# Second stage of a three-stage kernel: the first norm's moments taken for a group of four batches at once, the projection's weights asked for first

## The chip, the cores and the metric

The kernel runs on one NeuronCore of a Trainium2 chip. Its engines are TensorE (PE, with its weight loads PEld), VectorE (DVE), ScalarE (ACT), GpSimd (POOL) and SyncE (SP), which issues most DMAs. The metric is the device time of one launch in microseconds (us). In the runs shown the kernel before took 1683.54 to 1693.14 us, median 1690.3 us of three.

## The reference

Sixteen batches of 128 tokens with 512 features go through a cross attention over 2048 context rows, then a self attention with 16 heads, then a mixture of 32 experts with a shared feed-forward part. Each of the three is added to its input after a layer norm. Cut to the part around the change:

```python
def _layernorm(x, axis=-1, eps=1e-05):
    m = jnp.mean(x, axis=axis, keepdims=True)
    v = jnp.var(x, axis=axis, keepdims=True)
    return (x - m) / jnp.sqrt(v + eps)

x = x + xattn(_layernorm(x), ctx_1024, ...)
x = x + attn(_layernorm(x), Wq, Wk, Wv)        # 16 heads of 32, scores / sqrt(512), softmax
x = x + ffn(_layernorm(x), Wg, W1, W2, W3, Ws1, Ws2, Ws3)

def ffn(x, ...):
    scores = softmax(x @ Wg)                   # 32 experts, the four best of each token
    y = scatter_add over experts of swiglu(x[tok], W1[e], W2[e], W3[e]) * w
    z = swiglu(x, Ws1, Ws3, Ws2)               # the shared part
    return y + z
```

## The kernel before

Three blocks run one after the other with a barrier between them: cross attention, then self attention with routing and the shared feed-forward part, then the experts. The change is in the second block, `self_attention_and_routing`, alone.

Every product is split: an operand is rounded to a high part (ScalarE copies it, functions named `..._high`), the rest is its low part (VectorE subtracts, functions named `..._low`), and three matmuls make one product (`product`). So each tile between two products goes from TensorE over ScalarE and VectorE back to TensorE.

The second block works in four groups of four batches, `G = 4`. The first three groups are a hardware loop, the last stands alone. In each group TensorE projects keys (`project_k`), values (`project_v`) and queries, computes the attention of the four batches, and turns the second norm's rows (`xn_second`); the shared feed-forward part follows in four chunks of 128 hidden features, `shared_up`, and then `shared_down` for the four batches. Between them stand the first norm's transposes of the next group, `turn_normed(g + 1, n)`. Every engine takes its instructions strictly in the order in which its part of the block is written, and waits on semaphores (`Tally`); nothing reorders them. So the order around the change is written by hand, once for each engine.

The first norm of a batch goes over three engines. VectorE takes the moments (`bn_stats`, L1232, and `bn_aggr`, L1235), GpSimd the inverse spread (`inverse_spread`: an add at L1044 and a power at L1047), VectorE the norm into `xn_first` (L1243), TensorE turns it (L1469), ScalarE and VectorE split it into `xnT_hi` and `xnT_lo`. The tiles for the moments hold one batch, so each batch goes through the whole of this before the next one starts:

```python
def norm(g, n, x=x):
    moments(g, n, x)
    normed(g, n, x)
```

The next group's x is loaded into the first half of the probabilities' space (`x_next`, L1005) once the last probabilities are turned. In the tail of a group VectorE's order is: the inner part of hidden chunk 0 (`shared_inner`, L1379 and L1381, and the low part of the chunk), the routing (`choose`), chunk 1, norm 0 of the next group, the placing of the chosen pairs (`place`, L1342 on), chunk 2, norm 1, chunk 3, then norms 2 and 3 between the shared outputs. ScalarE takes for each chunk the gate (L1163) and the chunk's high part (L1166), and after all four the high parts of the next group's turned rows. `shared_down` of the first batches begins with the first three chunks (`early`) and waits for the low part of chunk 2.

At the block's start SP loads x and three constants, waits for GpSimd's `setup`, writes seven blocks of empty rows (L970 to L978), and then loads the attention's and the shared part's weights in six pieces of 1024 KB (`pieces`, L982) through two staging buffers. A buffer is loaded again when the piece in it has its high part (`weight_high`, ScalarE) and its low part (`weight_low`, VectorE). GpSimd zeroes the second pair of spread keys (`zero_spread`, L1053) ahead of its first inverse spread.

## Time and profile before

| what | us |
|---|---|
| median of three runs (1683.54 to 1693.14) | 1690.3 |
| the profiled execution | 1693.53 |
| its span | 1691.7 |
| first block, up to 680 us of the span | 680 |
| second block, 680 to 1210 | 530 |
| third block, from 1210 | 482 |

The profile is of one execution. Its rows give a start, a busy time, the engine, the line of the code, the operation, the tile written and the tiles read, and in square brackets the idle time of the engine ahead of it with what ended it. Over the whole span TensorE is busy 1498.0 us (89%), VectorE 1091.9 (65%), ScalarE 917.4 (54%) and GpSimd 474.5 (28%). In the second block alone, 680 to 1210 us, TensorE is busy 459.96 of 530 us, VectorE 259.50, ScalarE 182.48 and GpSimd 103.34, at a mean granted TensorE clock of 0.93. The DMA engines are busy 0.17 of it.

### The profile page before, as it was taken

Reading aid. Unit: us, or ns where it says so; the run is one execution under the profiler, and the core shown is the slowest. Engines: PE = TensorE matmul, PEld = TensorE weight load, DVE = VectorE, ACT = ScalarE, POOL = GpSimd, SP = SyncE. Lnnn points to the kernel's source line nnn. Section 1 sums busy time; section 2 is a strip of 40 time slices with the busy share of each in tenths; the row PEclk is TensorE's granted clock in tenths of the full one; section 3 lists DMA queues with packets and bytes.
Section 4 is the critical chain, followed back from the end, with each engine's and each line's share of the span. In section 5 each row is a group of like instructions: output and inputs, shape, how many; then the busy total and the mean of one; then the engine's idle time right before and its main releaser. Section 6 shows DMA issues by size and latency. Waiting matters only on the chain. (4 is left out here: it accounts for less than half of the span.)

```text
span 1691.7 us, 25814 instructions
## 1 busy us (share of the span) xinstructions
PE 1498.0 (89%) x7276; PEld 1212.8 (72%) x7276; DVE 1091.9 (65%) x1679; ACT 917.4 (54%) x1590; POOL 474.5 (28%) x424
## 2 busy tenths in 40 slices
PE   3899999999999998399899899899399999999674
PEld 2677777777777776278688688688278887787563
DVE  5788888788887883455445445445267777676564
ACT  5676776777776773243243243253156666666453
POOL 0111111212111110200320320310535666666333
PEclk9899999999999999599899899999689999999887
DMA  7766676666677761621021021110479999999776
GB/s 237 247 230 225 228 233 223 227 212 224 226 228 230 238 221 59 210 57 45 25 56 43 25 56 43 33 49 20 158 223 268 263 266 257 273 265 257 216 247 205
DMA packets 101759, 298.14 MB, mean 176 GB/s; under 512 B 16881, under 2 KB 34290, under 8 KB 94546
## 3 DMA queue, kind: packets, MB, share of 16 engines
q1 hardware_dynamic: 81714, 255.06, 44.4%
q0 software_dynamic: 20000, 42.55, 12.0%
q8 instruction: 19, 0.31, 0.1%
q14 instruction: 26, 0.21, 0.0%
HBM read 254.77 MB, written 34.41 MB: 171 GB/s over the span
## 5 line engine op out<-in xcount | busy, mean ns | idle before, releaser
L506 DVE TENSOR_TENSOR xa_ctx_lo<-xa_raw,xa_ctx_hi 128x1024 fp32r<-128x1024 f32 x256 | 338.6, 1347 | 61.5 <-ACT xa_ctx_hi L358 60.4
L358 ACT ACTIVATE xa_ctx_hi<-xa_raw 128x1024 fp32r<-128x1024 f32 x256 | 265.7, 1059 | 143.7 <-DMA xa_raw<-ctx_cols 66.6
L2012 DVE TENSOR_TENSOR ex_w_lo<-ex_w_raw,ex_w_hi 128x1024 fp32r<-128x1024 f32 (+1 forms) x96 | 169.7, 1770 | 83.7 <-ACT ex_w_hi L1883 82.2
L81 PE MATMUL ex_up<-ex_w_hi,ex_xT_hi 128*128 128x512 f32 x320 | 140.6, 439 | 31.7 <-DVE ex_w_lo L2012 29.2
L1883 ACT ACTIVATE ex_w_hi<-ex_w_raw 128x1024 fp32r<-128x1024 f32 (+1 forms) x96 | 143.3, 1496 | 44.3 <-DMA ex_w_raw<-W_expert 44.3
L1832 POOL DMA_INDIRECT out<-ex_y,ex_near_pair x64 | 125.8, 1965 | 117.9 <-ACT ex_y L1917 61.1
L308 POOL TENSOR_TENSOR xa_var_eps<-xa_mean_var,xa_eps_pow 128x1 f32<-128x1 f32 x16 | 3.0, 190 | 472.0 <-DVE xa_mean_var L525 472.0
L82 PE MATMUL ex_up<-ex_w_lo,ex_xT_hi 128*128 128x512 f32 x320 | 132.9, 415 | 0.0
L83 PE MATMUL ex_up<-ex_w_hi,ex_xT_lo 128*128 128x512 f32 x320 | 132.6, 414 | 0.0
L81 PE MATMUL xa_scores<-xa_ctx_hi,xa_cw_hi 128*128 128x512 f32 x256 | 102.8, 401 | 6.3 <-DVE xa_cw_lo L506 6.3
L81 PE MATMUL xa_summed<-xa_ctx_hi,xa_probsT_hi 128*128 128x512 f32 x256 | 106.9, 418 | 0.3
L1044 POOL TENSOR_TENSOR sa_var_eps<-sa_mean_var,sa_eps_pow 128x1 f32<-128x1 f32 x32 | 6.1, 190 | 345.5 <-DVE sa_mean_var L1235 345.5
L83 PE MATMUL xa_summed<-xa_ctx_hi,xa_probsT_lo 128*128 128x512 f32 x256 | 100.8, 394 | 0.0
L82 PE MATMUL xa_scores<-xa_ctx_lo,xa_cw_hi 128*128 128x512 f32 x256 | 100.8, 394 | 0.0
L82 PE MATMUL xa_summed<-xa_ctx_lo,xa_probsT_hi 128*128 128x512 f32 x256 | 100.6, 393 | 0.0
L83 PE MATMUL xa_scores<-xa_ctx_hi,xa_cw_lo 128*128 128x512 f32 x256 | 100.5, 392 | 0.0
L81 PEld LDWEIGHTS ex_up<-ex_w_hi,ex_xT_hi 128*128 128x128 f32 x320 | 64.2, 201 | 47.6 <-issue 35.4
L2012 DVE TENSOR_TENSOR ex_xT_lo<-ex_turn,ex_xT_hi 128x512 fp32r<-128x512 f32 x81 | 55.5, 686 | 52.7 <-ACT ex_xT_hi L1883 52.6
L1125 ACT ACTIVATE sa_probs<-sa_scores,sa_neg_max 128x128 f32<-128x128 f32 x256 | 72.5, 387 | 23.6 <-DVE sa_neg_max L1258 23.4
L1829 POOL DMA_INDIRECT ex_xg<-normed_rows,ex_near_pair x64 | 75.8, 1184 | 21.9 <-issue 19.2
L1917 ACT ACTIVATE ex_y<-ex_down,ex_near_pair 128x512 f32<-128x512 f32 x64 | 44.0, 688 | 63.7 <-PE ex_down L83 63.7
L83 PEld LDWEIGHTS ex_up<-ex_w_hi,ex_xT_lo 128*128 128x128 f32 x320 | 64.1, 200 | 16.1
(299 smaller groups left out, 3870.2 us busy)
## 6 DMA issues: line engine op xcount, KB each, us to landing
ex_w_raw<-W_expert SPq DMA_DIRECT2D x50, 1536.0 KB, 8.4
xa_raw<-ctx_cols SPq DMA_DIRECT2D x128, 512.0 KB, 4.7
xa_raw<-ctx_rows SPq DMA_DIRECT2D x128, 512.0 KB, 4.5
out<-sa_acc SPq DMA_DIRECT2D x18, 256.0 KB, 2.0
xa_x_in<-x SPq DMA_DIRECT2D x16, 256.0 KB, 5.5
xa_raw<-W_lT SPq DMA_DIRECT2D x8, 512.0 KB, 4.5
x_rows<-xa_x SPq DMA_DIRECT2D x16, 256.0 KB, 4.9
normed_rows<-sa_xn_second SPq DMA_DIRECT2D x16, 256.0 KB, 2.0
```

Source lines behind the costliest of these rows:

```text
L81: nc.tensor.matmul(out, sh, mh, start=first, stop=False)
L82: nc.tensor.matmul(out, sh, ml, start=False, stop=False)
L83: return nc.tensor.matmul(out, sl, mh, start=False, stop=last)
L358: return nc.scalar.activation(out, src, ACT.Copy)
L506: return V.tensor_tensor(out, raw, hi.bitcast(F32), ALU.subtract)
L1044: nc.gpsimd.tensor_tensor(var_eps[:], mean_var[:, 1:2], eps_pow[:, 0:1], ALU.add).then_inc(rstd_steps.sem, 1)
L1125: last = nc.scalar.activation(probs[:, h, :], S[:, c, r * P:(r + 1) * P], ACT.Exp, bias=neg_max[:, h:h + 1])
L1829: pool.indirect_dma_start(xg[:, u, :], None, normed, bass.IndirectOffsetOnAxis(ap=pairs, axis=0)).then_inc(gathered[u], 16)
L1832: pool.indirect_dma_start(out, bass.IndirectOffsetOnAxis(ap=pairs, axis=0), y[:, u, :], None, compute_op=ALU.add).then_inc(added, 16)
L1883: return nc.scalar.activation(out, src, ACT.Copy)
L1917: nc.scalar.activation(y[:, u, :], down[u % 2][:], ACT.Copy, scale=weight).then_inc(y_done.sem, 1)
L2012: return V.tensor_tensor(out, raw, hi.bitcast(F32), ALU.subtract)
```

## The change

All four batches of a group have their moments in one go, with tiles that hold four batches, and GpSimd makes one inverse spread of four columns (`first_inverse_spread`). The four norms follow one by one (`first_norm`). The second norm, whose batches come one at a time out of the attention, keeps its steps, with columns of the same tiles.

In a group's tail the moments of the next group now stand ahead of hidden chunk 0, norms 0 and 1 together between chunk 1 and the placing, and norms 2 and 3 together behind chunk 3. A chunk's inner part and its low part are now two functions (`shared_inner`, `hidden_low`), as are its gate and its high part on ScalarE (`shared_gate`, `hidden_high`), so that batch 0's turned rows are split between the two halves of chunk 3.

At the block's start the first two pieces of the weights are asked for ahead of SP's wait for the setup. ScalarE takes the first piece ahead of batch 0, VectorE waits for the constants only after the first norm, and GpSimd makes the inverse spread ahead of its zeroing.

```diff
-            for n, (src, _, _) in enumerate(pieces):
-                if n >= 2:
-                    sp.wait_ge(w_lo, n)
-                sp.dma_start(stage[n % 2], src).then_inc(w_landed[n % 2], 16)
+            def load_weights(n):
+                if n >= 2:
+                    sp.wait_ge(w_lo, n)
+                sp.dma_start(stage[n % 2], pieces[n][0]).then_inc(w_landed[n % 2], 16)
+
+            load_weights(0)
+            load_weights(1)
             sp.wait_ge(setup, 1)
...
+            for n in range(2, NW):
+                load_weights(n)
...
+            def first_inverse_spread(g):
+                pool.wait_ge(first_moments.sem, first_moments.value(g, 2 * G))
                 pool.nop(nofuse=True)
+                nc.gpsimd.tensor_tensor(var_eps[:], mean_var[:, :, 1], eps_pow[:, 0:1].to_broadcast([P, G]), ALU.add).then_inc(first_rstd.sem, 1)
+                pool.wait_ge(first_rstd.sem, first_rstd.value(g, 1))
                 pool.nop(nofuse=True)
+                nc.gpsimd.tensor_tensor(rstd[:], var_eps[:], eps_pow[:, 1:2].to_broadcast([P, G]), ALU.pow).then_inc(first_rstd.sem, 1)
...
+            first_inverse_spread(0)
             zero_spread(0)
-            for n in range(G):
-                inverse_spread(0, n)
 
             def step(g, more):
                 for j in range(G):
-                    inverse_spread(g, G + j)
-                if more:
-                    for n in range(G):
-                        inverse_spread(g + 1, n)
+                    inverse_spread(g, j)
+                if more:
+                    first_inverse_spread(g + 1)
                     zero_spread(g + 1)
...
+            weight_high(0)
             normed_high(0, 0)
-            weight_high(0)
...
-                for c in range(1, CF):
+                for c in range(1, CF - 1):
                     shared_gate(g, c)
-                if more:
-                    for n in range(G - 1):
-                        normed_high(g + 1, n)
+                    hidden_high(g, c)
+                shared_gate(g, CF - 1)
+                if more:
+                    normed_high(g + 1, 0)
+                hidden_high(g, CF - 1)
+                if more:
+                    normed_high(g + 1, 1)
+                    normed_high(g + 1, 2)
                     move_x(g, 0)
...
+            def group_moments(g, x=x):
+                dve.wait_ge(x_landed.sem, x_landed.value(g, 16))
+                for j in range(G):
+                    V.bn_stats(stats[:, j, :], x[:, j, :]).then_inc(first_moments.sem, 1)
+                dve.wait_ge(first_moments.sem, first_moments.value(g, G))
                 dve.nop(nofuse=True)
+                for j in range(G):
+                    V.bn_aggr(mean_var[:, j, :], stats[:, j, :]).then_inc(first_moments.sem, 1)
+
+            def first_norm(g, j, x=x):
+                dve.wait_ge(first_rstd.sem, first_rstd.value(g, 2))
+                dve.wait_ge(turned.sem, turned.value(g, j - 1 if j >= 2 else 0))
+                V.tensor_scalar(xn_first[:, j % 2, :], x[:, j, :], mean_var[:, j, 0:1], rstd[:, j:j + 1], ALU.subtract, ALU.mult)\
+                    .then_inc(first_normed.sem, 1)
...
-            dve.wait_ge(const_landed, 16 * 3)
-            dve.wait_ge(setup, 1)
...
-            norm(0, 0)
+            group_moments(0)
             dve.wait_ge(w_hi, 1)
             low(flat(wg[1][:]), flat(wg_raw[:]), flat(wg[0][:])).then_inc(w_lo, 1)
-            norm(0, 1)
+            first_norm(0, 0)
+            first_norm(0, 1)
+            weight_low(0)
             normed_low(0, 0)
-            weight_low(0)
-            norm(0, 2)
+            first_norm(0, 2)
             normed_low(0, 1)
+            first_norm(0, 3)
             weight_low(1)
-            norm(0, 3)
...
+                if more:
+                    group_moments(g + 1, x_next)
                 shared_inner(g, 0)
+                hidden_low(g, 0)
                 choose(g)
                 shared_inner(g, 1)
-                if more:
-                    norm(g + 1, 0, x_next)
+                hidden_low(g, 1)
+                if more:
+                    first_norm(g + 1, 0, x_next)
+                    first_norm(g + 1, 1, x_next)
                 place(g)
                 shared_inner(g, 2)
-                if more:
-                    norm(g + 1, 1, x_next)
+                hidden_low(g, 2)
                 shared_inner(g, 3)
                 if more:
                     normed_low(g + 1, 0)
-                    norm(g + 1, 2, x_next)
+                hidden_low(g, 3)
+                if more:
+                    first_norm(g + 1, 2, x_next)
+                    first_norm(g + 1, 3, x_next)
                     normed_low(g + 1, 1)
                 shared_out(g, 0)
                 if more:
-                    norm(g + 1, 3, x_next)
                     normed_low(g + 1, 2)
```

SP's order at the block's start, before:

```order
L965 DMA sa_x<-x_rows 128x4x512
...
L967 DMA sa_wg_raw<-W_g 128x128
L970 DMA pair_of_slot<-sa_empty_near 128x128
L972 DMA pair_of_slot<-sa_acc 96x512
L974 DMA pair_of_slot<-sa_acc 1x256
...
L982 DMA sa_probs<-W_qkT 128x2048
L982 DMA sa_probsT<-W_qkT 128x2048
L982 DMA sa_probs<-W_vT 128x2048
```

SP's order at the same place in the changed kernel:

```order
L969 DMA sa_x<-x_rows 128x4x512
...
L971 DMA sa_wg_raw<-W_g 128x128
L976 DMA sa_probs<-W_qkT 128x2048
L976 DMA sa_probsT<-W_qkT 128x2048
L981 DMA pair_of_slot<-sa_empty_near 128x128
L983 DMA pair_of_slot<-sa_acc 96x512
L985 DMA pair_of_slot<-sa_acc 1x256
...
L976 DMA sa_probs<-W_vT 128x2048
```

The two pieces of `W_qkT`, the query's and key's weights, moved from behind the stores of empty rows to right behind the constants.

VectorE's order in a group's tail, in the loop, before. `sa_hT` and `sa_hT_lo` are the hidden chunk and its low part, `sa_probs` is where the next group's x lies, `sa_exp_sum` is the first row of the placing:

```order
L1224 TENSOR_TENSOR sa_xnT_lo<-sa_turn,sa_xnT_hi 128x4x128
L1379 SCALAR_TENSOR_TENSOR sa_hT<-sa_gate,sa_scores 128x512
...
L1224 TENSOR_TENSOR sa_hT_lo<-sa_hT,sa_hT_hi 128x512
...
L1379 SCALAR_TENSOR_TENSOR sa_hT<-sa_gate,sa_scores 128x512
...
L1224 TENSOR_TENSOR sa_hT_lo<-sa_hT,sa_hT_hi 128x512
...
L1232 BN_STATS sa_stats<-sa_probs 128x6
...
L1235 BN_AGGR sa_mean_var<-sa_stats 128x2
...
L1243 TENSOR_SCALAR sa_xn_first<-sa_probs,sa_mean_var,sa_rstd 128x512
...
L1343 TENSOR_REDUCE sa_exp_sum<-sa_shifted 128x4
...
L1379 SCALAR_TENSOR_TENSOR sa_hT<-sa_gate,sa_scores 128x512
```

VectorE's order there in the changed kernel:

```order
L1247 TENSOR_TENSOR sa_xnT_lo<-sa_turn,sa_xnT_hi 128x4x128
...
L1252 BN_STATS sa_stats<-sa_probs 128x6 x4
...
L1256 BN_AGGR sa_mean_var<-sa_stats 128x2 x4
L1407 SCALAR_TENSOR_TENSOR sa_hT<-sa_gate,sa_scores 128x512
...
L1407 SCALAR_TENSOR_TENSOR sa_hT<-sa_gate,sa_scores 128x512
...
L1247 TENSOR_TENSOR sa_hT_lo<-sa_hT,sa_hT_hi 128x512
...
L1261 TENSOR_SCALAR sa_xn_first<-sa_probs,sa_mean_var,sa_rstd 128x512 x2
...
L1371 TENSOR_REDUCE sa_exp_sum<-sa_shifted 128x4
...
L1407 SCALAR_TENSOR_TENSOR sa_hT<-sa_gate,sa_scores 128x512
```

The moments of the next group's batches stand ahead of the first chunk's inner part, four in a row, where one stood behind the second chunk; two norms stand ahead of the placing where there was one.

The end of the same tail on VectorE, from the low part of chunk 2 on, before:

```order
L1224 TENSOR_TENSOR sa_hT_lo<-sa_hT,sa_hT_hi 128x512
L1232 BN_STATS sa_stats<-sa_probs 128x6
...
L1235 BN_AGGR sa_mean_var<-sa_stats 128x2
...
L1243 TENSOR_SCALAR sa_xn_first<-sa_probs,sa_mean_var,sa_rstd 128x512
L1379 SCALAR_TENSOR_TENSOR sa_hT<-sa_gate,sa_scores 128x512
...
L1381 SCALAR_TENSOR_TENSOR sa_hT<-sa_hT,sa_scores 128x512
...
L1224 TENSOR_TENSOR sa_hT_lo<-sa_hT,sa_hT_hi 128x512
L1224 TENSOR_TENSOR sa_xnT_lo<-sa_turn,sa_xnT_hi 128x4x128
L1232 BN_STATS sa_stats<-sa_probs 128x6
...
L1235 BN_AGGR sa_mean_var<-sa_stats 128x2
...
L1243 TENSOR_SCALAR sa_xn_first<-sa_probs,sa_mean_var,sa_rstd 128x512
```

The same end of the tail in the changed kernel:

```order
L1247 TENSOR_TENSOR sa_hT_lo<-sa_hT,sa_hT_hi 128x512
L1407 SCALAR_TENSOR_TENSOR sa_hT<-sa_gate,sa_scores 128x512
...
L1409 SCALAR_TENSOR_TENSOR sa_hT<-sa_hT,sa_scores 128x512
L1247 TENSOR_TENSOR sa_xnT_lo<-sa_turn,sa_xnT_hi 128x4x128
...
L1247 TENSOR_TENSOR sa_hT_lo<-sa_hT,sa_hT_hi 128x512
...
L1261 TENSOR_SCALAR sa_xn_first<-sa_probs,sa_mean_var,sa_rstd 128x512
...
L1247 TENSOR_TENSOR sa_xnT_lo<-sa_turn,sa_xnT_hi 128x4x128
L1420 TENSOR_TENSOR sa_acc<-sa_work,sa_x 128x512
```

Norm 1 with its moments left its place between chunks 2 and 3, the turned rows of batch 0 are split ahead of chunk 3's low part, and norms 2 and 3 follow it without moments of their own.

## Rows read from the trace of the kernel before

**Rows 1.** Waits of TensorE, 675 to 1160: us in total, times, longest.

```profile
PE sa_turn L1469 <- DVE sa_xn_first L1243: 47.2, 10, 14.6
```

**Rows 2.** TensorE's timeline, first turn: start, us, engine, line, tiles, [idle <-releaser].

```profile
809.91 0.60 PE L1469 MATMUL sa_turn<-sa_ident,sa_xn_first 128*128 128x128 f32 x4
814.64 1.11 PE L1469 MATMUL sa_turn<-sa_ident,sa_xn_first 128*128 128x128 f32 x4 [4.13 <-DVE sa_xn_first L1243]
...
822.51 0.60 PE L1469 MATMUL sa_turn<-sa_ident,sa_xn_first 128*128 128x128 f32 x4
822.86 0.48 PE L81 MATMUL sa_work<-sa_ws_hi,sa_hT_hi 128*128 128x512 f32 x1
...
826.11 0.65 PE L1469 MATMUL sa_turn<-sa_ident,sa_xn_first 128*128 128x128 f32 x4 [2.30 <-DVE sa_xn_first L1243]
...
830.95 0.39 PE L81 MATMUL sa_work<-sa_ws_hi,sa_hT_hi 128*128 128x512 f32 x1
...
833.75 0.39 PE L81 MATMUL sa_scores<-sa_xnT_hi,sa_wqk_hi 128*128 128x512 f32 x1
```

**Rows 3.** Windows: stretch, us, PE, PEld, DVE, ACT, POOL, PEclk, DMA, GB/s.

```profile
815.00:820.00 5.00, 5.00 (x15) 4.03 (x14) 3.01 (x7) 1.60 (x3) 0.74 (x2) 0.50 0.00 0
```

**Rows 4.** VectorE's timeline, first turn.

```profile
792.93 0.69 DVE L1379 SCALAR_TENSOR_TENSOR sa_hT<-sa_gate,sa_scores 128x512 f32<-128x512 f32 x1 [4.30 <-ACT sa_gate L1163]
...
803.32 0.69 DVE L1232 BATCH_NORM_STATS2 sa_stats<-sa_probs 128x6 f32<-128x512 f32 x1
...
805.45 0.55 DVE L1243 TENSOR_SCALAR sa_xn_first<-sa_probs,sa_mean_var,sa_rstd 128x512 f32<-128x512 f32 x1 [1.16 <-POOL sa_rstd L1047]
805.91 0.28 DVE L1343 TENSOR_REDUCE sa_exp_sum<-sa_shifted 128x4 f32<-128x128 f32 x1
...
809.23 0.68 DVE L1379 SCALAR_TENSOR_TENSOR sa_hT<-sa_gate,sa_scores 128x512 f32<-128x512 f32 x1
...
811.33 0.69 DVE L1224 TENSOR_TENSOR sa_hT_lo<-sa_hT,sa_hT_hi 128x512 fp32r<-128x512 f32 x1 [0.70 <-ACT sa_hT_hi L1086]
```

**Rows 5.** SyncE's timeline, first turn.

```profile
778.89 0.42 SPq L1005 DMA_DIRECT2D sa_probs<-x_rows  x1
```

**Rows 6.** DMA issues, 770 to 800: count, KB each, median us to landing.

```profile
sa_probs<-x_rows SPq DMA_DIRECT2D x1, 1024.0 KB, 5.9
```

**Rows 7.** TensorE's timeline, third turn.

```profile
1060.32 0.60 PE L1469 MATMUL sa_turn<-sa_ident,sa_xn_first 128*128 128x128 f32 x4
...
1083.23 0.39 PE L81 MATMUL sa_scores<-sa_xnT_hi,sa_wqk_hi 128*128 128x512 f32 x1
```

**Rows 8.** SyncE's timeline, start of the second block.

```profile
676.55 0.40 SPq L965 DMA_DIRECT2D sa_x<-x_rows  x1
...
685.43 0.57 SPq L982 DMA_DIRECT2D sa_probs<-W_qkT  x1
```

**Rows 9.** DMA issues, 655 to 735.

```profile
sa_probsT<-W_s SPq DMA_DIRECT2D x2, 1024.0 KB, 5.8
sa_x<-x_rows SPq DMA_DIRECT2D x1, 1024.0 KB, 5.7
sa_probs<-W_qkT SPq DMA_DIRECT2D x1, 1024.0 KB, 6.7
sa_probsT<-W_qkT SPq DMA_DIRECT2D x1, 1024.0 KB, 8.5
```

**Rows 10.** ScalarE's timeline, start of the second block.

```profile
694.62 1.91 ACT L1086 ACTIVATE sa_wqk_hi<-sa_probsT 128x2048 fp32r<-128x2048 f32 x1
```

**Rows 11.** VectorE's timeline, start of the second block.

```profile
699.40 2.28 DVE L1224 TENSOR_TENSOR sa_wqk_lo<-sa_probsT,sa_wqk_hi 128x2048 fp32r<-128x2048 f32 x1
...
720.74 2.29 DVE L1224 TENSOR_TENSOR sa_ws_lo<-sa_probsT,sa_ws_hi 128x2048 fp32r<-128x2048 f32 x1 [1.35 <-ACT sa_ws_hi L1086]
```

**Rows 12.** TensorE's timeline, start of the second block.

```profile
706.84 0.79 PE L81 MATMUL sa_scores<-sa_xnT_hi,sa_wqk_hi 128*128 128x512 f32 x1 [1.49 <-DVE sa_xnT_lo L1224]
...
726.17 0.47 PE L81 MATMUL sa_work<-sa_wv_hi,sa_xnT_hi 128*128 128x512 f32 x1 [0.47 <-DVE sa_v L1395]
```

More of the change, by code:

```diff
@@ L841, in self_attention_and_routing @@
         xnT_lo = m.sb("xnT_lo", [P, KD, G * P], F32R)
-        stats = m.sb("stats", [P, 6])
-        mean_var = m.sb("mean_var", [P, 2])
-        var_eps = m.sb("var_eps", [P, 1])
-        rstd = m.sb("rstd", [P, 1])
+        stats = m.sb("stats", [P, G, 6])
+        mean_var = m.sb("mean_var", [P, G, 2])
+        var_eps = m.sb("var_eps", [P, G])
+        rstd = m.sb("rstd", [P, G])
         q_hi, q_lo = xnT_hi, xnT_lo
@@ L898, in self_attention_and_routing @@
         x_moved = m.tally("x_moved", G, 1)
-        norm_steps = m.tally("norm_steps", 3 * 2 * G)
-        rstd_steps = m.tally("rstd_steps", 2 * 2 * G)
+        first_moments = m.tally("first_moments", 2 * G)
+        first_rstd = m.tally("first_rstd", 2)
+        first_normed = m.tally("first_normed", G)
+        norm_steps = m.tally("norm_steps", 3 * G)
+        rstd_steps = m.tally("rstd_steps", 2 * G)
         turned = m.tally("turned", 2 * G, 1)
@@ L1005, in step @@
                         sp.dma_start(x_next, x1_in[bass.ds(g * G + G, G)].rearrange("b p d -> p b d")).then_inc(x_landed.sem, 16)
-                    sp.wait_ge(norm_steps.sem, norm_steps.value(g, 3 * (G + j) + 3))
+                    sp.wait_ge(norm_steps.sem, norm_steps.value(g, 3 * j + 3))
                     sp.dma_start(normed_out[bass.ds((g * G + j) * P, P), :], xn_second[:, j % 2, :]).then_inc(normed_stored[j % 2].sem, 16)
@@ L1224, in low @@
                 return V.tensor_tensor(out, raw, hi.bitcast(F32), ALU.subtract)
-            def moments(g, n, x=x):
-                j = n % G
-                if n == 0:
-                    dve.wait_ge(x_landed.sem, x_landed.value(g, 16))
-                if n >= G:
-                    dve.wait_ge(mix_steps.sem, mix_steps.value(g, 6 * j + 6))
-                V.bn_stats(stats[:], x[:, j, :]).then_inc(norm_steps.sem, 1)
-                dve.wait_ge(norm_steps.sem, norm_steps.value(g, 3 * n + 1))
-                dve.nop(nofuse=True)
-                V.bn_aggr(mean_var[:], stats[:]).then_inc(norm_steps.sem, 1)
@@ new lines, in first_norm, with moments @@
+            def first_norm(g, j, x=x):
[3 more added lines that the diff above has]
+                    .then_inc(first_normed.sem, 1)
+            def moments(g, j):
+                dve.wait_ge(mix_steps.sem, mix_steps.value(g, 6 * j + 6))
+                V.bn_stats(stats[:, j, :], x[:, j, :]).then_inc(norm_steps.sem, 1)
+                dve.wait_ge(norm_steps.sem, norm_steps.value(g, 3 * j + 1))
+                dve.nop(nofuse=True)
+                V.bn_aggr(mean_var[:, j, :], stats[:, j, :]).then_inc(norm_steps.sem, 1)
@@ L1244, in normed, with second_norm @@
+            def second_norm(g, j):
+                dve.wait_ge(rstd_steps.sem, rstd_steps.value(g, 2 * j + 2))
+                dve.wait_ge(turned.sem, turned.value(g, G + j - 1 if j >= 2 else 0))
+                dve.wait_ge(normed_stored[j % 2].sem, normed_stored[j % 2].value(g, 16 * (j // 2)))
+                V.tensor_scalar(xn_second[:, j % 2, :], x[:, j, :], mean_var[:, j, 0:1], rstd[:, j:j + 1], ALU.subtract, ALU.mult)\
                     .then_inc(norm_steps.sem, 1)
-            def norm(g, n, x=x):
-                moments(g, n, x)
-                normed(g, n, x)
@@ L1416, in step @@
                         mix_out(g, j - 1)
-                        moments(g, G + j - 1)
+                        moments(g, j - 1)
                     if j + 1 < G:
@@ L1420, in step @@
                     if j:
-                        normed(g, G + j - 1)
+                        second_norm(g, j - 1)
                     if j + 1 < G:
@@ L1427, in step @@
                 mix_out(g, G - 1)
-                norm(g, 2 * G - 1)
+                moments(g, G - 1)
+                second_norm(g, G - 1)
                 normed_low(g, 2 * G - 1)
+                if more:
+                    group_moments(g + 1, x_next)
                 shared_inner(g, 0)
+                hidden_low(g, 0)
                 choose(g)
                 shared_inner(g, 1)
+                hidden_low(g, 1)
                 if more:
-                    norm(g + 1, 0, x_next)
+                    first_norm(g + 1, 0, x_next)
+                    first_norm(g + 1, 1, x_next)
                 place(g)
                 shared_inner(g, 2)
-                if more:
-                    norm(g + 1, 1, x_next)
+                hidden_low(g, 2)
                 shared_inner(g, 3)
@@ L1463, in turn_normed @@
                 j = n % G
-                pe.wait_ge(norm_steps.sem, norm_steps.value(g, 3 * n + 3))
+                if n < G:
+                    pe.wait_ge(first_normed.sem, first_normed.value(g, n + 1))
+                else:
+                    pe.wait_ge(norm_steps.sem, norm_steps.value(g, 3 * j + 3))
                 pe.wait_ge(xnT_lo_done.sem, xnT_lo_done.value(g, n - 1))
```

24 lines of the change are left out of this document (12 added, 12 removed).

## The prediction, written before the changed kernel was run

> **What bounds the kernel now.** I read the waits of TensorE over the second stage first. One wait dwarfs the others there: the transposes of the first norm wait for VectorE's normed rows ten times, 47.2 us together, 14.6 us the longest [rows 1]. The longest is the start of the stage; nearly all of the rest falls in the three turns from one group of four batches to the next and in the start. So I read the timeline of TensorE over the first turn [rows 2]. The reader should see one batch transposed at 809.91, then a hole of 4.13 us, the second batch, and after 823 another hole of 2.30 us. From the first transpose to the first key projection of the next group pass 833.75 - 809.91 = 23.8 us. The work between is 16 transposes and 48 matmuls of 512 columns. At full rate four transposes take 0.35 us (822.51 to 822.86) and twelve matmuls 2.80 us (830.95 to 833.75): 4 x 0.35 + 4 x 2.80 = 12.6 us. So 11.2 us of this turn are lost. The holes are 6.4 us of that. The rest is the clock: behind the hole the granted clock is 0.50, the level of 1.2 GHz, for the whole stretch from 815 to 820, in which 15 matrix instructions went [rows 3].
>
> The timeline of VectorE shows why the rows come late [rows 4]. Batch 0 of the next group has its moments, the wait for the inverse spread on GpSimd (1.16 us idle) and its norm only at 803.32 to 805.91; the routing's placing and the inner part of hidden chunk 2 follow, and only then batch 1. From moments to the norm's start is 805.45 - 803.32 = 2.1 us for each batch, in VectorE's strict order. The same engine sat idle 4.30 us until 792.93.
>
> **The change, part by part: the three turns.** Per turn VectorE keeps its four bn_stats (0.69 each [rows 4]), four aggregations and four norms; GpSimd gives up six of its eight small operations. What counts is where they stand.
>
> The moments of four batches now stand ahead of shared chunk 0. At most 4 x 0.69 us plus a few tenths for the aggregations: I take 3.1 us, inside the 4.30 us hole. Its cover needs the next group's x: that load is issued at 778.89 and takes 5.9 us [rows 5, 6], so it is there at 784.8; the moments can begin at 792.93 - 4.30 = 788.6 and are done by 791.7, with 1.2 us to spare. If that cover were gone, everything behind it on VectorE (hidden chunk 0, routing, chunks 1 to 3) and TensorE's later chunks would be late by the same amount. The inverse spread of four columns is not in the trace. For one column, with both semaphores, it makes an idle of 1.16 us; between that and four times that (4.6 us) it would end by 796.3, and it is wanted at 803.32. Its cost here is nothing.
>
> At 803.32 the norms of batches 0 and 1 now go at once, one every 0.46 us (805.45 to 805.91). Placing begins at 804.24 instead of 805.91, and lasts 809.23 - 805.91 = 3.32 us as before; chunk 2's inner part starts at 807.56, and its low part ends 2.10 + 0.69 us later, at 810.35 [rows 4]. TensorE comes free at 809.91 as now; it transposes both batches in 0.70 us and wants chunk 2 at 810.61. So the hole of 4.13 us closes, with only 0.26 us of slack. What is late next is therefore VectorE's chain for chunk 2.
>
> Behind it I followed the queues with the same durations. ScalarE's gate 3 waits for TensorE to about 810.2 and takes 0.6; then it turns to batch 0's high part before chunk 3's, which hides behind VectorE's inner part (1.4 us). Chunk 3's low part ends near 813.6; TensorE wants it at 810.61 + 18 x 0.233 = 814.8. The norms of batches 2 and 3 end at 814.6, ahead of the transposes at 815.5 and 816.6; shared output 0 (about 816.5) is ahead of its buffer's next user at 816.9. These slacks are 0.4 to 1.2 us. With no hole, TensorE goes through its 12.6 us, and the next group starts at 822.5: 11.2 us gained. The second turn repeats the first (so two of these). The third took 1083.23 - 1060.32 = 22.9 us [rows 7], since less of it was at half clock, and gives 10.3. Sum: 11.2 + 11.2 + 10.3 = 32.7 us. The lower bound: if no hole but the slow clock of one remained in each, 3 x 2.4 = 7 us less.
>
> GpSimd's zeroing of the spread keys, queued behind the inverse spread, waits for the last shared output in both kernels, and SP's stores and key copies follow the same events, so they move with TensorE. In the last group there is no next norm; it and the experts only start earlier. The stage ends with GpSimd's sixteen scatters behind the last placing, which moves with the rest.
>
> **The start of the stage.** Before, SP waits for GpSimd's setup, sends seven stores of constants, and asks for the first weights at 685.43; they land 6.7 us later, 692.1 [rows 8, 9]. Now both first quarters of the weights follow the constants at about 678.5. Ahead of them in the same queue is x, issued 676.55, landed 5.7 us later, at 682.3 [rows 8, 9]. The two quarters before landed 8.5 + 0.6 - 6.7 = 2.4 us apart, one 1024 KB load per 2.4 us, so behind x they should land at about 684.8 and 687.3. The seven stores now queue behind 2 MB and finish some 5 us later; ScalarE wants them first when it copies the keys, after 700, so this is hidden.
>
> Next: moments 682.3 to 685.5; inverse spread to 686.7 (now ahead of GpSimd's zeroing, which nobody wants before the key copies); norms 0 and 1 to 687.7; the transposes, at half clock 1.11 us [rows 2], done at 688.4 and 689.3; ScalarE, which took the first quarter before them, then the two high parts (0.6 each) and the second quarter, 1.91 us [rows 10], at 690.0 to 691.9. VectorE makes that quarter's low part at 691.9 instead of 699.40 [rows 11]: 7.5 us gained. The remaining batches are normed between, and TensorE can project at about 695.5 instead of 706.84 [rows 12]: 11.3 us.
>
> But the other weights hang on that path, and they become late next. Each buffer is loaded again only after its low part: 5.8 us to land [rows 9], 1.91 high, 2.29 low, 10 us a round, two rounds. The last low part ends now at 720.74 + 2.29 = 723.03, which is 21.3 us behind the second quarter's (701.68) [rows 11], some of it because ScalarE stood waiting for batch 3. Between the bare 20.0 and 21.3 I take 20.0, as that wait goes away: 694.2 + 20.0 = 714.2, a gain of 8.8 us. TensorE, already waiting 0.47 us for the value rows behind these weights at 726.17 [rows 12], will wait there some 2.5 us more. The two holes of the first turn left 23.8 - 12.6 - 6.4 = 4.8 us of slow clock behind them, 2.4 each; if this new hole does the same, the start gives 8.8 - 2.4 = 6.4 us, and if no round loses anything, 9.4. I take 8.5.
>
> The landing of x has a price only by bounds. The second quarter followed the first by one load's time, so loads of one queue seem to go one after the other, and then x keeps its 5.7 us. If x shared evenly with both quarters until all had landed, it would be late by their 4.8 us, all of it on this path, and the start would give 8.5 - 4.8 = 3.7. The Trainium skill, page "DMA: Bandwidth & Descriptors", section "Queues, rings and completion order", says that a DMA engine takes the descriptors of one ring in order, while loads may complete out of order. By that rule the start gives 8.5, by even sharing 3.7.
>
> **Sum.** 32.7 + 8.5 = 41.2 us off the profiled execution's 1693.5 (span 1691.7): 1652.3. That execution lies 3.2 us above the median of the runs, 1690.3, so the median should come to 1649.
>
> **Rivals.**
> 1. The start gives next to nothing: x arrives late behind 2 MB more traffic, by the 4.8 us above or more. For it: all loads share one queue. Against it: x is issued 2 us earlier. With half of the 3.7 us left: 1690.3 - 32.7 - 1.8 = 1656.
> 2. The turns close by half. The 0.26 us of slack ahead of chunk 2 is the weak point; a hole there of 3 us and the 2.4 us of slow clock behind it would lose 5.4 us per turn: 1690.3 - 8.5 - 32.7 + 16.2 = 1665. Against it: every duration in that chain is from a row of the same instructions.
> 3. It doesn't do what it says, because TensorE then waits at the same places for the hidden chunks: 1690. Against it: TensorE's waits name the normed rows, and chunk 2 was done at 812.02, before the second batch came.
> 4. Slower: the group's moments block VectorE, because the next x lands late. Each us after 789.8 then delays hidden chunk 0, the routing and the whole turn. It would have to eat 11 us in each turn and the start's share of 3: the load would have to land at 804 instead of 784.8, 25 us after its issue instead of 5.9. With 20 us lost per turn it would be 1690.3 - 41.2 + 60 = 1709. Nothing in the rows speaks for it.
>
> **How the numbers follow.** Forecast 0.70, rival 1 0.10, rival 2 0.12, rival 3 0.04, rival 4 0.04. About 0.5%, 8.5 us, is what a measurement of this kernel can tell from no change; the first three are beyond it: faster 0.92, same 0.04, slower 0.04. The range: at the low end the full 11.3 us of the start and 33 of the turns, 1646, less the 7 us by which the fastest run before lay under the median, 1639; at the high end past rival 1 to the edge of rival 2, 1664.
>
> **What would show it.** Right: in each turn eight transposes in a row, no wait of TensorE over 0.5 us until the next key projection, about 12.6 us for the turn, clock 1.0 throughout; the first key projection about 11 us earlier in the stage; a new wait of 2 to 3 us for the value rows. Wrong: a wait of VectorE's moments on a DMA in the turns, a hole ahead of chunk 2's products, or x landing much more than 5.7 us after its issue.

## The result, and the profile after

The changed kernel takes 1646.95 us (median of five, 1645.88 to 1655.06) against 1690.3 us before: ratio 0.9756, 95% interval 0.9724 to 0.9787. The forecast was 1649 us, range 1639 to 1664.

The profiled execution of the changed kernel is the longest of its five, 1655.06 us with a span of 1652.9. Its 38.8 us less span than before split as follows. Up to the issue of the second block's load of x: 676.55 before [rows 8], 672.30 after, 4.25 us less. From there to the first gather of the experts: 1213.64 - 676.55 = 537.1 before, 1169.11 - 672.30 = 496.8 after, 40.3 us less. From there to the end: 478.1 before, 483.8 after, 5.7 us more. The first and third stretch are unchanged code. In the eleven runs below the third lies between 468 and 479 us, the first between 672 and 680; they vary by themselves. The change is worth 40.3 us in the trace, where the prediction had 41.2.

The waits of TensorE over the second block; what waits, for what, total, times, longest. They answer to [rows 1].

```profile
PE sa_turn L1509 <- DVE sa_xn_first L1261: 19.4, 2, 17.9
PE sa_work L81 <- DVE sa_xnT_lo L1247: 5.6, 4, 1.4
PE sa_scores L81 <- DVE sa_xnT_lo L1247: 4.8, 5, 2.4
...
PE sa_work L81 <- DVE sa_v L1425: 1.2, 1, 1.2
```

Ten waits for normed rows have become two, both at the start of the block: the turns have none left. (The 5.6 us of the second line were there before, in the same size.) TensorE's timeline over the first turn (start, duration, line, tiles, count; in brackets an idle time and what ended it) answers to [rows 2]:

```profile
798.94 1.04 PE L1509 MATMUL sa_turn<-sa_ident,sa_xn_first 128*128 128x128 f32 x8
799.73 0.48 PE L81 MATMUL sa_work<-sa_ws_hi,sa_hT_hi 128*128 128x512 f32 x1
800.05 0.40 PE L82 MATMUL sa_work<-sa_ws_lo,sa_hT_hi 128*128 128x512 f32 x1
...
804.74 0.60 PE L1509 MATMUL sa_turn<-sa_ident,sa_xn_first 128*128 128x128 f32 x4
...
805.87 0.60 PE L1509 MATMUL sa_turn<-sa_ident,sa_xn_first 128*128 128x128 f32 x4
...
811.92 0.40 PE L81 MATMUL sa_scores<-sa_xnT_hi,sa_wqk_hi 128*128 128x512 f32 x1
```

Eight transposes in a row, no bracket on any line down to the next group's first key projection. The three turns as windows (length, busy time and instructions of each engine, granted clock, DMA):

```profile
798.94:811.92 12.98, 12.98 (x65) 10.70 (x64) 7.90 (x13) 5.19 (x9) 0.00 (x0) 1.00 0.16 61
912.47:925.46 12.99, 12.99 (x66) 10.70 (x65) 7.87 (x13) 5.18 (x9) 0.00 (x0) 1.00 0.16 61
1027.54:1040.52 12.98, 12.98 (x65) 10.70 (x64) 7.89 (x13) 5.19 (x9) 0.00 (x0) 1.00 0.16 61
```

TensorE is busy for all of each turn, at a granted clock of 1.00 (2.4 GHz), where it stood at 0.50 behind the hole [rows 3]. The turns took 23.84, 23.99 and 22.91 us before and take 38.95 us together now: 31.8 us less. The timeline of VectorE, to be held against [rows 4]:

```profile
777.58 2.46 DVE L1252 BATCH_NORM_STATS2 sa_stats<-sa_probs 128x6 f32<-128x512 f32 x4
780.14 0.38 DVE L1256 BATCH_NORM_AGGREGATE sa_mean_var<-sa_stats 128x2 f32<-128x6 f32 x4
781.97 0.69 DVE L1407 SCALAR_TENSOR_TENSOR sa_hT<-sa_gate,sa_scores 128x512 f32<-128x512 f32 x1 [1.45 <-ACT sa_gate L1178]
...
792.37 1.00 DVE L1261 TENSOR_SCALAR sa_xn_first<-sa_probs,sa_mean_var,sa_rstd 128x512 f32<-128x512 f32 x2
...
798.70 0.69 DVE L1247 TENSOR_TENSOR sa_hT_lo<-sa_hT,sa_hT_hi 128x512 fp32r<-128x512 f32 x1 [0.70 <-ACT sa_hT_hi L1101]
```

The moments and aggregations (2.9 us) are done at 780.5 and VectorE still idles 1.45 us for the gate: they are hidden. Both norms stand ready for the transposes 5.6 us early, and chunk 2's low part ends at 799.39, before TensorE wants it at 799.73.

At the start of the block, SP's queue and the landings (kilobytes, us from issue to landing), against [rows 8, 9]:

```profile
672.30 0.40 SPq L969 DMA_DIRECT2D sa_x<-x_rows  x1
...
674.41 0.74 SPq L976 DMA_DIRECT2D sa_probs<-W_qkT  x1
675.19 0.43 SPq L976 DMA_DIRECT2D sa_probsT<-W_qkT  x1
```

```profile
sa_x<-x_rows SPq DMA_DIRECT2D x1, 1024.0 KB, 5.9
sa_probs<-W_qkT SPq DMA_DIRECT2D x1, 1024.0 KB, 7.5
sa_probsT<-W_qkT SPq DMA_DIRECT2D x1, 1024.0 KB, 10.7
```

x keeps its 5.9 us (5.7 before), with 2 MB of weights behind it. VectorE and GpSimd there:

```profile
678.19 2.47 DVE L1252 BATCH_NORM_STATS2 sa_stats<-sa_x 128x6 f32<-128x512 f32 x4 [8.64 <-DMA sa_x<-x_rows]
...
682.71 4.19 DVE L1261 TENSOR_SCALAR sa_xn_first<-sa_x,sa_mean_var,sa_rstd 128x512 f32<-128x512 f32 x2 [1.38 <-POOL sa_rstd L1056]
686.82 2.28 DVE L1247 TENSOR_TENSOR sa_wqk_lo<-sa_probs,sa_wqk_hi 128x2048 fp32r<-128x2048 f32 x1
...
691.13 2.28 DVE L1247 TENSOR_TENSOR sa_wqk_lo<-sa_probsT,sa_wqk_hi 128x2048 fp32r<-128x2048 f32 x1
...
709.70 2.29 DVE L1247 TENSOR_TENSOR sa_ws_lo<-sa_probsT,sa_ws_hi 128x2048 fp32r<-128x2048 f32 x1 [2.04 <-ACT sa_ws_hi L1101]
```

```profile
682.63 1.79 POOL L1070 MEMSET sa_hT_hi<- 128x2048 f32 x1
684.37 1.79 POOL L1070 MEMSET sa_hT_lo<- 128x2048 f32 x1
```

The two norms took 4.19 us. The same pair took 1.00 at 792.37. They lie beside GpSimd's two zeroings (682.63 to 686.16), which stood ahead of the inverse spread before. Nothing in the prediction had this. What TensorE got, against [rows 12]:

```profile
694.74 0.79 PE L81 MATMUL sa_scores<-sa_xnT_hi,sa_wqk_hi 128*128 128x512 f32 x1 [2.37 <-DVE sa_xnT_lo L1247]
...
715.13 0.47 PE L81 MATMUL sa_work<-sa_wv_hi,sa_xnT_hi 128*128 128x512 f32 x1 [1.19 <-DVE sa_v L1425]
```

Counted from the load of x, the first projection comes at 22.44 us instead of 30.29, the products behind the value rows at 42.83 instead of 49.62: 6.8 us gained, of which 6.72 are still there at the first turn's start (126.64 instead of 133.36).

### The profile page after: what moved, and what is told of

It reads as the page before. It is cut to its first block and busy times, and to the rows that moved or that the text cites. A ratio compares the mean times of both kernels' runs of the same rounds, so it can differ in the third digit from the quotient of the medians.

```text
span 1652.9 us, 25718 instructions
## 1 busy us (share of the span) xinstructions
PE 1482.7 (90%) x7276; PEld 1203.7 (73%) x7276; DVE 1092.6 (66%) x1679; ACT 919.2 (56%) x1590; POOL 474.8 (29%) x400
## 5 line engine op out<-in xcount | busy, mean ns | idle before, releaser
L1872 POOL DMA_INDIRECT out<-ex_y,ex_near_pair x64 | 133.0, 2078 | 117.2 <-ACT ex_y L1957 66.0
L1923 ACT ACTIVATE ex_xT_hi<-ex_turn 128x512 fp32r<-128x512 f32 x81 | 47.9, 592 | 50.2 <-PE ex_turn L2132 49.5
```

The costliest lines, as they stand in the source:

```text
L1872: pool.indirect_dma_start(out, bass.IndirectOffsetOnAxis(ap=pairs, axis=0), y[:, u, :], None, compute_op=ALU.add).then_inc(added, 16)
L1923: return nc.scalar.activation(out, src, ACT.Copy)
```

## The experiments

One table for all; times in us behind the issue of the load of x in each kernel's own trace. "First projection" is the first matmul on turned rows, "value rows" the product behind the value rows that waits above; turns run from first transpose to first key projection, the block from the issue of x to the first gather of the experts. The ratio is to the kernel before on the same chip, with its 95% interval; "one run" is a single time.

| kernel | pair of norms | first projection | value rows | three turns | block | time, ratio |
|---|---|---|---|---|---|---|
| before | one by one | 30.29 | 49.62 | 23.84, 23.99, 22.91 | 537.1 | 1690.3 |
| changed | 4.19 | 22.44 | 42.83 | 12.98, 12.99, 12.98 | 496.8 | 0.9756 [0.9724, 0.9787] |
| changed, again | 4.19 | 22.29 | 42.44 | 12.98, 12.99, 12.98 | 498.0 | 0.9782 [0.9751, 0.9812] |
| turns alone | one by one | 30.34 | 49.23 | 12.98, 12.99, 12.98 | 503.6 | 0.9821 [0.9763, 0.9878] |
| start alone | 4.19 | 22.34 | 42.78 | 23.57, 23.87, 24.02 | 530.9 | 0.9971 [0.9942, 1.0001] |
| moments late | 4.19 | 21.89 | 42.08 | 19.74, 18.81, 18.82 | 513.3 | 0.9862 [0.9825, 0.9898] |
| norms split | 4.19 | 22.22 | 42.46 | 13.19, 13.18, 13.18 | 500.1 | 1653.61, one run |
| weights late | 4.19 | 25.59 | 45.73 | 12.98, 12.98, 12.98 | 501.1 | 0.9818 [0.9771, 0.9865] |
| zeroing first | 1.00 | 19.67 | 39.70 | 12.99, 12.99, 12.98 | 493.4 | 0.9743 [0.9705, 0.9781] |
| zeroing twice | 5.77 | 24.06 | 44.15 | 12.98, 12.99, 12.98 | 499.9 | 1645.59, one run |
| zeroing last | 1.00 | 19.29 | 39.41 | 12.98, 12.98, 12.98 | 493.5 | 0.9752 [0.9718, 0.9786] |
| zeroing last, again | 1.00 | 19.39 | 39.53 | 12.98, 12.98, 12.99 | 495.1 | 0.9742 [0.9709, 0.9776] |
| two-operand norms | 1.42 | 19.63 | 39.89 | 12.99, 12.98, 12.98 | 493.8 | 1648.47, one run |

Between turns a group takes 100.4 to 102.1 us in every kernel, and the block's length carries that besides what was changed; so the columns ahead of it are the sharper measure. They have a spread too: the five traces with the changed kernel's start (changed, again, start alone, moments late, norms split) have the first projection at 21.89 to 22.44 and the value rows at 42.08 to 42.83.

### The parts apart

The turns alone keep the start of the kernel before; the start alone keeps its turns. The main lines of the first:

```diff
 # turns alone: at the start of the block
-            load_weights(0)
-            load_weights(1)
...
-            first_inverse_spread(0)
             zero_spread(0)
+            for n in range(G):
+                start_inverse_spread(n)
...
-            group_moments(0)
+            start_norm(0)       # moments, inverse spread and norm of one batch after the other
```

> The turns' part of the change alone: the three turns as in the changed kernel, the start of the stage as in the kernel before (norms one by one with an inverse spread each, zeroing ahead of them, projection weights behind the seven stores). If start and turns add up as the prediction has it, each turn takes 12.98 us from the first transpose to the first key projection, some 32 us less in the three, the second block (from the first group's load to the second group's) keeps only the start's 6.8 us more than in the changed kernel (500.5 against 493.7), and the time is about 0.981 of before. Rival, that part of the turns' gain hangs on an earlier start (GpSimd or the x load running ahead): the turns take more than 14 us or the ratio is above 0.985.

> The start's part alone: moments of the first group's four batches in one go with one inverse spread, zeroing behind it, projection weights asked for ahead of the seven stores; the three turns as in the kernel before. If the parts add up: the first projection some 22.4 us after the load of x is issued (30.3 before), the value rows' wait at 42.8 (49.6 before), a gain of 6.8 us, ratio about 0.996, turns at 23.8 us. Since the zeroing stands behind the spread here too, both theories of the slow norms expect the pair of them at 4.2 us. Rival, that the start gives next to nothing: value rows at 48 or later, ratio 0.999 or more.

Both as the first theory had it. The turns take 12.98 us whatever the start does, and the start reaches the value rows at 42.78 whatever the turns do. In the trace the parts give 33.47 and 6.15 us of block, together 39.62 of the 40.28; the ratios multiply to 0.979. In time the start alone can't be told from no change, since its interval reaches 1.0001; its gain is shown by the trace. The start alone also shows the pair of norms at 4.19 us.

### Why the turns closed

```diff
 # moments late
                 normed_low(g, 2 * G - 1)
-                if more:
-                    group_moments(g + 1, x_next)
                 shared_inner(g, 0)
...
                 if more:
+                    group_moments(g + 1, x_next)
                     first_norm(g + 1, 0, x_next)
                     first_norm(g + 1, 1, x_next)
                 place(g)
```

> The changed kernel with the moments of the next group's four batches moved from ahead of shared chunk 0 to right ahead of the first two norms, all else kept. Theory: ahead of chunk 0 they (2.9 us with the aggregations, 777.58 to 780.52) and the inverse spread (780.66 to 782.0) lie in idle time; at the later place VectorE has no idle time, so the norms come 2.9 + 1.6 = 4.5 us later, chunk 2's low part too, and TensorE gets a hole of about 4.3 us after the transposes and a stretch of lower clock behind it: 17 to 20 us a turn (12.98 in the changed kernel), 13 to 20 us in all, ratio 0.982 to 0.987. Rival, that the gain came from norming in pairs and VectorE has room at that place as well: turns below 14 us and ratio 0.976.

The first turn of that kernel as a window, and the timelines of TensorE and of VectorE in it:

```profile
802.29:822.03 19.74, 15.69 (x65) 12.57 (x64) 11.54 (x29) 5.70 (x10) 0.00 (x0) 0.83 0.10 40
```

```profile
802.29 1.04 PE L1508 MATMUL sa_turn<-sa_ident,sa_xn_first 128*128 128x128 f32 x8
807.38 0.79 PE L81 MATMUL sa_work<-sa_ws_hi,sa_hT_hi 128*128 128x512 f32 x1 [4.05 <-DVE sa_hT_lo L1247]
```

```profile
795.72 2.47 DVE L1252 BATCH_NORM_STATS2 sa_stats<-sa_probs 128x6 f32<-128x512 f32 x4
798.29 0.38 DVE L1256 BATCH_NORM_AGGREGATE sa_mean_var<-sa_stats 128x2 f32<-128x6 f32 x4
800.29 1.00 DVE L1261 TENSOR_SCALAR sa_xn_first<-sa_probs,sa_mean_var,sa_rstd 128x512 f32<-128x512 f32 x2 [1.63 <-POOL sa_rstd L1056]
...
806.63 0.69 DVE L1247 TENSOR_TENSOR sa_hT_lo<-sa_hT,sa_hT_hi 128x512 fp32r<-128x512 f32 x1 [0.70 <-ACT sa_hT_hi L1101]
```

The norms still come in a pair, and the transposes still go eight in a row. But moments, aggregations and the wait of 1.63 us for the inverse spread now stand in VectorE's chain for chunk 2, and TensorE waits 4.05 us for its low part (4.3 expected); behind the hole its matmuls follow each other at 0.43 us instead of 0.233, the granted clock is 0.83 over the turn instead of 1.00, and the turn takes 19.74 us. The three turns lose 18.4 of their 31.8 us. Hence the place of the moments, in idle time, is what gives more than half of the turns' gain.

```diff
 # norms split: batch 1's norm where the kernel before had it
                     first_norm(g + 1, 0, x_next)
-                    first_norm(g + 1, 1, x_next)
                 place(g)
                 shared_inner(g, 2)
                 hidden_low(g, 2)
+                if more:
+                    first_norm(g + 1, 1, x_next)
```

> The changed kernel with the norm of batch 1 in the turns put back behind chunk 2's low part (where the kernel before had it); the moments stay ahead of chunk 0. Theory: since its moments and spread are done, this norm costs 0.5 us there: batch 1's transposes come about 0.6 us later than batch 0's end, the turn takes 13.3 to 13.8 us instead of 12.98, some 2 us in all. Rival, that the place of the two norms (ahead of the placing) is what closed the hole: turns of 16 us or more.

The turn takes 13.19 us, 0.2 more than in the changed kernel, even less than the 0.3 to 0.8 expected. Once moments and spread are done beforehand, the place of batch 1's norm hardly counts. The other changes of order in the tail (batch 0's turned rows between the two halves of chunk 3, norms 2 and 3 behind it) had no run of their own; what each is worth is open.

### What the start lost

> The changed kernel with the zeroing of the spread keys put back ahead of the first inverse spread (two lines exchanged at the stage's start). Theory: the two first norms took 4.19 us because GpSimd's two zeroings (1.79 us each) ran beside them and kept VectorE out; then the pair takes 1.0 us here, the first projection starts about 3.2 us earlier (19.2 us behind the load of x instead of 22.4), the value rows' wait comes at about 39.6 instead of 42.8, and the time falls by about 3 us, to 0.974 of before. Rival one, something else slows these norms (weights landing in SBUF, which then are the same): the pair still takes about 4.2 us. Rival two, the zeroing beside the four moments slows those instead: the moments take over 4 us (2.5 in the changed kernel) and nothing is won.

> The changed kernel with the zeroing at the stage's start done twice over (two more memsets of 1.79 us, the same place behind the first inverse spread). If VectorE is kept out for as long as GpSimd zeroes, the pair of first norms takes about 7.7 us (4.19 in the changed kernel) and the first projection comes about 3.5 us later, 26 us behind the load of x. If it is only the first norm's start that collides with something, or if the landing weights slow them, the pair stays near 4.2 us and the projection at 22.4.

> The changed kernel with the zeroing held back until all four first norms are done (GpSimd waits for them). Theory from the runs so far: only the norms were kept out by the zeroing, the moments and the low parts (two operands) were not. Then the pair of norms takes 1.0 us as with the zeroing ahead, the inverse spread no longer queues behind it (0.4 us sooner), the first projection comes 19.2 us behind the load of x (19.7 with the zeroing ahead, 22.4 in the changed kernel), and the low parts of the weights keep their 2.28 us though the zeroing now runs beside them. Rival: the low parts are kept out as the norms were; then one of 2.28 us takes up to 5 us and the projection comes at 22 or later.

> The changed kernel with the start's first two norms written as a two-operand operation (scalar_tensor_tensor, the inverse spread broadcast along the row as the second operand) in place of tensor_scalar; the zeroing stays where the changed kernel has it, beside them. Theory: the zeroing keeps out VectorE's tensor_scalar form and not the two-operand form, which so far ran beside it undisturbed; then the two take about 1.3 us (2 x 0.69, some of it overlapping) instead of 4.19, and the first projection comes about 19.5 us behind the load of x. Rival: whatever VectorE reads of x or writes to the normed rows at that moment is kept out, whatever its form: 4.2 us again, projection at 22.4.

```diff
 # zeroing first
-            first_inverse_spread(0)
             zero_spread(0)
+            first_inverse_spread(0)
 # zeroing twice
             first_inverse_spread(0)
...
+            for t in spread[1]:
+                nc.gpsimd.memset(t[:].bitcast(F32), 0.0).then_inc(zeroed_before, 1)
+            pool.wait_ge(zeroed_before, 2)
             zero_spread(0)
 # zeroing last
             first_inverse_spread(0)
+            pool.wait_ge(first_normed.sem, first_normed.value(0, G))
             zero_spread(0)
 # two-operand norms, batches 0 and 1 at the start
-            first_norm(0, 0)
-            first_norm(0, 1)
...
+                V.scalar_tensor_tensor(xn_first[:, j % 2, :], x[:, j, :], mean_var[:, j, 0:1], rstd[:, j:j + 1].to_broadcast([P, D]),
+                                       ALU.subtract, ALU.mult).then_inc(first_normed.sem, 1)
+
+            start_norm(0)
+            start_norm(1)
```

With the zeroing first, VectorE's moments run beside it and the norms do not:

```profile
678.34 2.47 DVE L1252 BATCH_NORM_STATS2 sa_stats<-sa_x 128x6 f32<-128x512 f32 x4 [8.58 <-DMA sa_x<-x_rows]
...
683.34 1.00 DVE L1261 TENSOR_SCALAR sa_xn_first<-sa_x,sa_mean_var,sa_rstd 128x512 f32<-128x512 f32 x2 [1.86 <-POOL sa_rstd L1056]
```

```profile
678.41 1.80 POOL L1070 MEMSET sa_hT_hi<- 128x2048 f32 x1 [0.15 <-POOL sa_empty_near L1047]
680.15 1.80 POOL L1070 MEMSET sa_hT_lo<- 128x2048 f32 x1
```

The moments keep their 2.47 us, the pair falls to 1.00, and projection and value rows come 2.8 and 3.1 us earlier. Both rivals fall. Having moved the zeroing behind the inverse spread shortens VectorE's wait for the spread by 0.48 us (1.38 instead of 1.86) and lengthens the pair by 3.19. With the zeroing done twice, VectorE, TensorE and GpSimd:

```profile
682.61 5.77 DVE L1267 TENSOR_SCALAR sa_xn_first<-sa_x,sa_mean_var,sa_rstd 128x512 f32<-128x512 f32 x2 [1.38 <-POOL sa_rstd L1057]
688.30 2.27 DVE L1253 TENSOR_TENSOR sa_wqk_lo<-sa_probs,sa_wqk_hi 128x2048 fp32r<-128x2048 f32 x1
```

```profile
686.61 1.09 PE L1515 MATMUL sa_turn<-sa_ident,sa_xn_first 128*128 128x128 f32 x4 [17.93 <-DVE sa_xn_first L1267]
688.44 1.11 PE L1515 MATMUL sa_turn<-sa_ident,sa_xn_first 128*128 128x128 f32 x4 [0.73 <-DVE sa_xn_first L1267]
```

```profile
684.28 1.79 POOL L1077 MEMSET sa_hT_lo<- 128x2048 f32 x1
686.22 1.88 POOL L1071 MEMSET sa_hT_hi<- 128x2048 f32 x1
688.05 2.08 POOL L1071 MEMSET sa_hT_lo<- 128x2048 f32 x1
```

The pair takes 5.77 us, between the 4.19 of the rivals and the 7.7 that I expected, and the projection comes at 24.06 instead of 26: a miss in size. TensorE turned batch 0 at 686.61 there, about as early as in the changed kernel, and batch 1 at 688.44. So one norm got in at the gap of 0.15 us between the second memset's end (686.07) and the third's start, where GpSimd waits for a semaphore, and the other waited for the third. VectorE is kept out memset by memset, not for the whole queue. A gap is not the condition: between the first and second, whose rows meet, no norm got in; between the third and fourth, whose rows meet too (688.10 and 688.05), the other did, and the fourth memset took 2.08 us instead of 1.79. What decides it there stays open. Its low part at 688.30 ran beside the fourth memset in 2.27 us. With the zeroing last:

```profile
689.90 1.00 DVE L1262 TENSOR_SCALAR sa_xn_first<-sa_x,sa_mean_var,sa_rstd 128x512 f32<-128x512 f32 x2 [1.38 <-POOL sa_rstd L1056]
...
695.33 2.29 DVE L1248 TENSOR_TENSOR sa_wqk_lo<-sa_probsT,sa_wqk_hi 128x2048 fp32r<-128x2048 f32 x1
```

```profile
695.56 1.80 POOL L1070 MEMSET sa_hT_hi<- 128x2048 f32 x1 [5.71 <-DVE sa_xn_first L1262]
697.30 1.80 POOL L1070 MEMSET sa_hT_lo<- 128x2048 f32 x1
```

The low part beside the zeroing keeps its 2.29 us, and the projection comes at 19.29. And with the zeroing where the changed kernel has it but the norms in the other form:

```profile
687.80 1.42 DVE L1328 SCALAR_TENSOR_TENSOR sa_xn_first<-sa_x,sa_mean_var,sa_rstd 128x512 f32<-128x512 f32 x2 [1.38 <-POOL sa_rstd L1056]
```

```profile
687.72 1.80 POOL L1070 MEMSET sa_hT_hi<- 128x2048 f32 x1
689.46 1.79 POOL L1070 MEMSET sa_hT_lo<- 128x2048 f32 x1
```

Same tiles, same moment, same memsets: 1.42 us instead of 4.19. That settles it. The zeroing keeps out the operation with one tensor operand in SBUF and two scalars per row (tensor_scalar), and neither the form with two tensor operands nor the moments.

The Trainium skill, page "SBUF — State Buffer", section "Who interferes with whom", states this: VectorE and GpSimd share one pair of ports; a tensor_scalar that may use both of VectorE's pairs holds or awaits it exclusively; and an operation with two SBUF operands collides only with a GpSimd instruction that reads. The four runs agree, with 4.19 us in the changed kernel against 5.77 with more memsets, 1.00 without one beside the norms, and 1.42 in the other form. Applied to the move of the zeroing, the section names the collision; its price is from these runs.

```diff
 # weights late
-            load_weights(0)
-            load_weights(1)
...                                     # the seven stores
-            for n in range(2, NW):
+            for n in range(NW):
                 load_weights(n)
```

> The changed kernel with the first two weight loads put back behind the seven stores at the stage's start. Theory: the first quarter then lands some 15.6 us after the load of x is issued (9.6 in the changed kernel), ScalarE holds batch 0's high part behind it, and the first projection comes at about 26 us instead of 22.4, the value rows' wait at 46 instead of 42.8; about 3 us of time, ratio 0.9775. Rival, that norms and zeroing alone set the start and the weights' order gives nothing: projection at 22.4, value rows at 42.8.

Projection 25.59 and value rows 45.73, both as expected: asking for the weights first is worth 2.9 us of the start's 6.8 (45.73 - 42.83), or up to 3.7 against the earliest trace with the same start (42.08). The rest is put down to moments and norms by subtraction; it was not run by itself. The ratio, 0.9818, is above the 0.9775 expected, which lies just inside its interval.

### A version ahead of both

> The changed kernel itself, to stand beside the next run on the same chip: ratio to before about 0.9755; the second block (first load of the stage to the first gather of the next) 494 to 497 us, the pair of first norms 4.2 us.

> The changed kernel with the zeroing held back until the four first norms are done, again, beside the changed kernel on the same chip. The 3.3 us that its start wins in the trace, if nothing later gives them back, are 0.2% of the time: ratio to before about 0.9735, 0.002 under the changed kernel's. Rival, that the time is set elsewhere: the same ratio as the changed kernel's, the trace's gain given back later.

Side by side on one chip the changed kernel's ratio is 0.9782 and its block 498.0 us, both above what was expected. The zeroing held back takes 1646.76 us (1637.39 to 1651.42) and the changed kernel 1653.39 (1646.43 to 1655.39). The trace explains 2.9 us of the 6.6 (value rows 39.53 against 42.44; blocks 495.1 and 498.0). The intervals of the two ratios still overlap, so the rival, that the gain is given back later, is not excluded by the time. What is shown is the earlier start, in all four traces without the collision. The zeroing put first has the same ratio (0.9743 and 0.9742), so no form is shown to be the fastest.

## Why the prediction was right, and which term was mis-sized

- The turns: right in mechanism and size. 12.6 us were worked out, 12.98 measured. The 0.38 us are nearly all in rows that were added up too tightly: eight transposes take 0.79 instead of 2 x 0.35, and the first matmul behind each of the three sets of transposes 0.32 instead of 0.233 (799.73 to 800.05). 31.8 us gained for 32.7 predicted.
- The cover of the moments ("with 1.2 us to spare"): VectorE's idle time after them is 1.45 us. The inverse spread of four columns, bounded at 1.16 to 4.6 us, takes 1.63 with its semaphores where it is waited for. Taken out of that cover, the same instructions cost 18.4 us, as the moved moments show.
- The slack of 0.26 us ahead of chunk 2 is 0.34 (799.39 to 799.73).
- x not delayed by the weights behind it: right, 5.9 us. Even sharing with both quarters would have made it 5.7 + 4.8 = 10.5.
- The start, 8.5 us: the mis-sized term, 6.8 measured, still inside its bounds of 6.4 to 9.4. The step that failed is the parenthesis that the inverse spread was "now ahead of GpSimd's zeroing, which nobody wants before the key copies". Nobody waits for the zeroing, but the norms collide with it. The second quarter's low part was due 694.2 - 676.55 = 17.65 us behind the load of x; it ended at 21.11 (691.13 + 2.28 - 672.30), and at 17.96 with the zeroing held back. So this one omission is nearly all of the error on that path. One of the prediction's signs failed by it: the first projection comes 7.85 us earlier (30.29 - 22.44), not about 11; with the zeroing held back it comes 11.0 and 10.9 us earlier in the two traces (19.29 and 19.39).
- Two errors behind it went the other way. The two rounds of weights took 39.69 - 21.11 = 18.6 us instead of 20.0, since a load landed in about 5 us (4.9 for the values' weights), and the wait for the value rows is 1.19 us in all, where 2.5 more than the 0.47 before were forecast, so the sign of a new wait of 2 to 3 us failed as well. With the zeroing held back the start gives 10.2 and 10.1 us (49.62 - 39.41 and 49.62 - 39.53), above the upper bound of 9.4, for which the prediction shows no working: that the 6.8 us lie inside the bounds is in part errors that cancel. The quarters landed 1.4 and 2.8 us later behind the load of x than I had (7.5 and 10.7 us after their issue), which cost nothing: ScalarE was at the second one's high part only after batch 1's. (Its 687.3 for the second landing is 0.2 more than its own sum, 682.3 + 4.8.)
- That the sum met the median this well has luck in it: besides those errors, the unchanged code before and behind the block moves by some 8 and 11 us from run to run, more than the start's error.

## What to carry to other kernels

Look for small serial chains over several engines that repeat per tile (here moments, spread, norm), and put their first part for a whole group where the engine idles anyway; the gain is the hole plus the slow clock behind it. When an instruction changes its place on GpSimd's queue, ask not only who waits for it but what VectorE does beside it: a memset that nobody waits for held up a tensor_scalar for its whole length. Where the memset can't move, the two-operand form of the same norm goes through.

## What the runs showed of the hardware that was not expected

- A GpSimd memset of 128 x 2048 fp32 (1.79 us) keeps VectorE's fp32 tensor_scalar on SBUF out until it ends, two of them back to back for 3.5 us; bn_stats (2.47 us for four) and two-operand subtractions (2.29 us) beside it are not slowed, and the norm in the two-operand form takes 1.42 us for two.
- GpSimd's power of 128 x 4 takes 1.03 us, of 128 x 1 0.55 us: less than in proportion.
